# The q, k and v projection of a sparse attention layer: work spread over ScalarE and GpSimd, oscillation multiplied into the rotary tables

## What was changed

A function of its own, `project_qkv_conv`, takes the place of `project_qkv` for this layer. The gain is multiplied into the cosine table; the sine table is multiplied by the gain with its channel pairs swapped, so that the swap matmul can act on the raw projection. ScalarE takes the first tap of q, k and v, all taps of v, the copy of the projection out of PSUM and the first two bf16 casts; GpSimd adds the taps of v. The batches are written out, with an order for each engine; the next batch's rows, transposes and first taps are issued ahead of the last pieces of the one before. There are two more tile buffers for the pieces and a third one for the rotated tile.

```diff
--- before.py
+++ after.py
...
+def project_qkv_conv(core, name, wqkv_dram, qk_dram, v_dram, tables, *, rows, statistics):
+    nc = core.nc
+    with Stage(core, name) as st:
...
+        xrow = st.sb("xrow", [P, TB, D])
+        xt = st.sb("xt", [P, DC, PAD + S])
+        conv = st.sb("conv", [P, 3, DC, S])
+        scaled = st.sb("scaled", [P, DC, S])
+        raw = st.sb("raw", [P, 2, S])
+        turned = st.sb("turned", [P, 3, S])
+        rest = st.sb("rest", [P, S])
+        left = st.sb("left", [P, 2, S])
+        part = st.sb("part", [P, N, 3, S], BF16)
+        vt = st.sb("vt", [P, NH, TB, VW])
+        taps = st.sb("taps", [P, 3, 4])
+        swap = st.sb("swap", [P, P])
+        cos_t, sin_t = st.sb("cos", [P, S]), st.sb("sin", [P, S])
+        gain, gain_sin = st.sb("gain", [P, DC, S]), st.sb("gain_sin", [P, DC, S])
...
+        @block.sync
+        def _(sp):
+            for b in range(B):
+                for n in range(N):
+                    c, which = cw(n)
+                    sp.wait_ge(third_out, b * N + n + 1)
+                    for i in range(3):
+                        sp.dma_start(qk_dram[which, i, b * D + c * P:b * D + (c + 1) * P, :],
+                                     part[:, n, i, :]).then_inc(part_out[n], 16)
+                sp.wait_ge(v_full, b + 1)
+                sp.dma_start(v_dram[b * NH:(b + 1) * NH, :, :].rearrange("h p e -> p h e"),
+                             vt[:].rearrange("p h t e -> p h (t e)")).then_inc(v_out, 16)
+            for sem in part_out:
+                sp.wait_ge(sem, B * 48)
+            sp.wait_ge(v_out, B * 16)
...
+        @block.tensor
+        def _(pe):
+            def transposes(b):
+                for t in range(TB):
+                    n = t // 2
+                    if t % 2 == 0 and n >= 2:
+                        pe.wait_ge(tr_free, b * HT + n - 1)
+                    pe.wait_ge(row_full, b * TB + t + 1)
+                    for c in range(DC):
+                        k0 = (c * 2 + t % 2) * P
+                        last = nc.tensor.transpose(tp[:, n % 2, k0:k0 + P], xrow[:, t, c * P:(c + 1) * P], core.ident[:])
+                    if t % 2:
+                        last.then_inc(tr_full, 1)
+            def project(b, n):
+                c, which = cw(n)
+                if n < 2:
+                    pe.wait_ge(conv_full, b * 2 + which + 1)
+                if b * N + n >= 2:
+                    pe.wait_ge(raw_full, b * N + n - 1)
+                for half in range(2):
+                    for d in range(DC):
+                        k0 = which * D + c * P
+                        last = nc.tensor.matmul(sc[:, n % 2, half * 512:(half + 1) * 512], wqkv[:, d, k0:k0 + P],
+                                                conv[:, which, d, half * 512:(half + 1) * 512],
+                                                start=(d == 0), stop=(d == DC - 1))
+                last.then_inc(sc_full, 1)
+            def swapped(b, n):
+                pe.wait_ge(raw_full, b * N + n + 1)
+                pe.wait_ge(sw_free, DC + b * N + n)
+                for half in range(2):
+                    last = nc.tensor.matmul(sw[:, half * 512:(half + 1) * 512], swap[:],
+                                            raw[:, n % 2, half * 512:(half + 1) * 512], start=True, stop=True)
+                last.then_inc(sw_full, 1)
+            def values(b):
+                pe.wait_ge(scaled_used, 3 * b + 3)
+                for t in range(TB):
+                    n = b * HT + t // 2
+                    if t == 0:
+                        pe.wait_ge(tr_free, min(b + 2, B) * HT)
+                    if t % 2 == 0 and t >= 4:
+                        pe.wait_ge(val_free, n - 1)
+                    for c in range(DC):
+                        last = nc.tensor.matmul(tp[:, n % 2, (t % 2) * D:(t % 2 + 1) * D], conv[:, 2, c, t * P:(t + 1) * P],
+                                                wqkv[:, c, 2 * D:3 * D], start=(c == 0), stop=(c == DC - 1))
+                    if t % 2:
+                        last.then_inc(val_full, 1)
+            transposes(0)
+            for c in range(DC):
+                pe.wait_ge(gain_full, c + 1)
+                if c:
+                    pe.wait_ge(sw_free, c)
+                for half in range(2):
+                    last = nc.tensor.matmul(sw[:, half * 512:(half + 1) * 512], swap[:],
+                                            gain[:, c, half * 512:(half + 1) * 512], start=True, stop=True)
+                last.then_inc(sw_full, 1)
+            for b in range(B):
+                if b:
+                    pe.wait_ge(val_free, b * HT)
+                project(b, 0)
+                project(b, 1)
+                swapped(b, 0)
+                project(b, 2)
+                swapped(b, 1)
+                project(b, 3)
+                swapped(b, 2)
+                swapped(b, 3)
+                if b + 1 < B:
+                    transposes(b + 1)
+                values(b)
+        @block.scalar
+        def _(act):
+            def columns(b):
+                if b:
+                    act.wait_ge(conv_full, b * 2)
+                for n in range(HT):
+                    act.wait_ge(tr_full, b * HT + n + 1)
+                    nc.scalar.activation(xt[:, :, PAD + n * 2 * P:PAD + (n + 1) * 2 * P],
+                                         tp[:, n % 2, :].rearrange("p (c t) -> p c t", c=DC), ACT.Copy).then_inc(tr_free, 1)
+                act.drain()
+                for i in range(2):
+                    if b:
+                        act.wait_ge(sc_full, b * N)
+                    nc.scalar.activation(conv[:, i], xt[:, :, 0:S], ACT.Identity, scale=taps[:, i, 0:1]).then_inc(tap_full, 1)
+            def scale_values(b, j):
+                if j == 0:
+                    if b:
+                        act.wait_ge(val_full, b * HT)
+                    nc.scalar.activation(conv[:, 2], xt[:, :, 0:S], ACT.Identity, scale=taps[:, 2, 0:1])
+                    return
+                if b * 3 + j > 1:
+                    act.wait_ge(scaled_used, b * 3 + j - 1)
+                nc.scalar.activation(scaled[:], xt[:, :, j:j + S], ACT.Identity, scale=taps[:, 2, j:j + 1]).then_inc(scaled_full, 1)
+            def copy_raw(b, n):
+                act.wait_ge(sc_full, b * N + n + 1)
+                if b * N + n >= 2:
+                    act.wait_ge(sw_full, DC + b * N + n - 1)
+                    act.wait_ge(raw_used, b * N + n - 1)
+                nc.scalar.activation(raw[:, n % 2, :], sc[:, n % 2, :], ACT.Copy,
+                                     scale=0.25 if n % 2 == 0 else 1.0).then_inc(raw_full, 1)
+            def first(b, n):
+                act.wait_ge(whole, b * N + n + 1)
+                if b:
+                    act.wait_ge(part_out[n], b * 48)
+                nc.scalar.activation(part[:, n, 0, :], turned[:, (b * N + n) % 3, :], ACT.Copy).then_inc(first_out, 1)
+            def second(b, n):
+                act.wait_ge(less, b * N + n + 1)
+                nc.scalar.activation(part[:, n, 1, :], left[:, n % 2, :], ACT.Copy).then_inc(second_out, 1)
+            def copy_values(b):
+                if b:
+                    act.wait_ge(v_out, b * 16)
+                for n in range(HT):
+                    act.wait_ge(val_full, b * HT + n + 1)
+                    nc.scalar.activation(vt[:, :, 2 * n:2 * n + 2, 0:HD],
+                                         tp[:, n % 2, :].rearrange("p (t h d) -> p h t d", t=2, h=NH),
+                                         ACT.Copy).then_inc(val_free, 1)
+                act.drain().then_inc(v_full, 1)
+            act.wait_ge(ones_set, 1)
+            act.wait_ge(pad_set, 1)
+            for n in range(DC + 1):
+                act.wait_ge(angle_full, n + 1)
+                nc.scalar.activation(wave, rest[:], ACT.Sin).then_inc(wave_full, 1)
+                if n == 0:
+                    columns(0)
+            for b in range(B):
+                scale_values(b, 0)
+                scale_values(b, 1)
+                copy_raw(b, 0)
+                copy_raw(b, 1)
+                scale_values(b, 2)
+                first(b, 0)
+                copy_raw(b, 2)
+                first(b, 1)
+                second(b, 0)
+                scale_values(b, 3)
+                copy_raw(b, 3)
+                first(b, 2)
+                second(b, 1)
+                first(b, 3)
+                second(b, 2)
+                if b + 1 < B:
+                    columns(b + 1)
+                second(b, 3)
+                copy_values(b)
+        @block.gpsimd
+        def _(pool):
+            nc.gpsimd.iota(pos, pattern=[[1, S]], base=0, channel_multiplier=0,
+                           allow_small_or_imprecise_dtypes=True).then_inc(pos_full, 1)
+            nc.gpsimd.memset(vt[:, :, :, HD:VW], 1.0).then_inc(ones_set, 1)
+            for b in range(B):
+                for j in range(1, 4):
+                    pool.wait_ge(scaled_full, b * 3 + j)
```

(159 more changed lines are left out.)

## The program it belongs to

```python
qkv = x @ qkv_w.T
q, k, v = jnp.split(qkv, 3, axis=-1)
q = _dendritic(q, kernel_q)      # out[s] = sum over i of kernel[i] * in[s - 3 + i], four taps along the sequence
k = _dendritic(k, kernel_k)
v = _dendritic(v, kernel_v)
q = _oscillatory(q, pos, gamma_freq, theta_freq, phase)   # x * gain, gain = 0.5 + 0.3 cos(...) + 0.2 cos(...)
k = _oscillatory(k, pos, gamma_freq, theta_freq, phase)   # gain depends on channel and position alone
# 16 heads of 16
q = _rope(q, cosf, sinf)         # (xe * c - xo * sn, xe * sn + xo * c) on pairs of channels
k = _rope(k, cosf, sinf)
scores = jnp.einsum('bhqd,bhkd->bhqk', q, k) * scale      # then causal mask, top 102, softmax, @ v
```

## The kernel as it stood

| | |
|---|---|
| time, median of three runs | 7216.91 us (7216.82 to 7223.69) |
| profiled execution | 7205.72 us, its span 7203.9 us |
| TensorE busy in the span | 5395.3 us (75%) |
| VectorE busy | 4564.6 us (63%) |
| ScalarE busy | 3538.1 us (49%) |
| GpSimd busy | 1694.7 us (24%) |

### Profiler output for the unedited kernel

One profiled execution on the slowest core, in us unless ns is written; L12 is line 12 of the kernel. 1 busy time (PEld: TensorE's weight loads), 2 busy tenths in 40 slices (PEclk: granted clock), 3 DMA queues, 4 the chain that ended last, 5 costly groups with the idle time before them and its releaser, 6 DMA issues. The chain is left out here.

```text
span 7203.9 us, 120927 instructions
## 1 busy us (share of the span) xinstructions
PE 5395.3 (75%) x33824; PEld 3072.4 (43%) x33825; DVE 4564.6 (63%) x10303; ACT 3538.1 (49%) x6857; POOL 1694.7 (24%) x5167
## 2 busy tenths in 40 slices
PE   6789666896799579987945566666676664799878
PEld 3468355683344234435622233333333332344355
DVE  4433388335688557752288788888888876577531
ACT  1012222121366226651200999999999991266512
POOL 0030200312000000000000676677666760000000
PEclk9889888897899779998967678877777776799989
DMA  0043100232444253431012111111111112534310
GB/s 31 0 137 110 40 0 0 88 114 101 105 75 80 61 151 60 79 64 45 6 43 85 33 34 33 32 34 34 32 32 34 34 26 61 152 63 74 68 40 23
DMA packets 321652, 416.88 MB, mean 58 GB/s; under 512 B 61665, under 2 KB 208482, under 8 KB 321058
## 3 DMA queue, kind: packets, MB, share of 16 engines
q1 hardware_dynamic: 308770, 377.19, 21.9%
q0 software_dynamic: 12288, 33.57, 1.5%
HBM read 257.30 MB, written 152.04 MB: 57 GB/s over the span
## 5 line engine op out<-in xcount | busy, mean ns | idle before, releaser
L2173 ACT ACTIVATE attn_b_heads_signs<-attn_b_heads_scores,attn_b_heads_at_now 128x256 bf16<-128x256 f32 (+6 forms) x1792 | 1465.0, 819 | 68.8 <-POOLq L2314 32.8
L1705 ACT ACTIVATE ffn_heads_pt<-ffn_heads_sct 128x1024 f32<-128x1024 f32 (+3 forms) x768 | 588.5, 810 | 354.7 <-PE ffn_heads_sct L1636 271.3
L2065 PE MATMUL attn_b_heads_sc<-attn_b_heads_ka,attn_b_heads_qa 96*128 96x512 bf16 (+3 forms) x768 | 319.0, 499 | 482.5 <-DVE attn_b_heads_scores L2352 384.9
L1758 DVE TENSOR_REDUCE ffn_heads_nmax<-ffn_heads_sc 128x1 f32<-128x512 f32 (+1 forms) x896 | 585.7, 687 | 148.8 <-PE ffn_heads_sc L1610 81.2
L1607 PE MATMUL ffn_heads_sc<-ffn_heads_ks,ffn_heads_qs 96*128 96x512 bf16 (+3 forms) x1536 | 484.4, 344 | 72.2 <-DMA ffn_heads_v<-v_rows 58.1
L2407 DVE MAX8 attn_b_heads_below<-attn_b_heads_sc 128x8 f32<-128x256 f32 (+6 forms) x448 | 371.3, 833 | 122.1 <-issue 80.0
L2352 DVE TENSOR_SCALAR_CACHE_REDUCE attn_b_heads_scores<-attn_b_heads_sc 128x128 f32<-128x128 f32 (+7 forms) x512 | 373.3, 757 | 84.9 <-PE attn_b_heads_sc L2068 72.2
L1632 PE MATMUL ffn_heads_sct<-ffn_heads_qs,ffn_heads_ks 99*128 99x512 bf16 (+3 forms) x1536 | 409.6, 329 | 8.7 <-ACT ffn_heads_pt L1705 7.8
L2384 DVE TENSOR_SCALAR_CACHE_REDUCE attn_b_heads_above<-attn_b_heads_scores,attn_b_heads_below 128x256 bf16<-128x256 f32 (+6 forms) x448 | 363.2, 873 | 42.2 <-POOL attn_b_heads_below L2291 42.2
L1705 ACT ACTIVATE attn_a_heads_pt<-attn_a_heads_sct 128x1024 f32<-128x1024 f32 (+3 forms) x384 | 297.1, 812 | 162.5 <-PE attn_a_heads_sct L1636 122.5
L2191 ACT ACTIVATE attn_b_heads_pt<-attn_b_heads_sct 128x512 f32<-128x512 f32 x576 | 333.9, 592 | 81.2 <-PE attn_b_heads_sct L2119 80.2
(11 more groups left out here) (430 smaller groups left out, 12619.0 us busy)
## 6 DMA issues: line engine op xcount, KB each, us to landing
qk<-ffn_qkv_part SPq DMA_DIRECT2D x96, 256.0 KB, 2.2
ffn_heads_qs<-qk SPq DMA_DIRECT2D x192, 128.0 KB, 4.3
ffn_heads_ks<-qk SPq DMA_DIRECT2D x192, 128.0 KB, 6.5
ffn_xs<-rows_sorted SPq DMA_DIRECT2D x36, 512.0 KB, 4.2
products_sorted<-ffn_y SPq DMA_DIRECT2D x36, 512.0 KB, 3.2
v_rows<-ffn_qkv_vt SPq DMA_DIRECT2D x8, 2048.0 KB, 8.0
ffn_heads_v<-v_rows SPq DMA_DIRECT2D x32, 512.0 KB, 8.5
qk<-attn_a_qkv_part SPq DMA_DIRECT2D x48, 256.0 KB, 2.2
```

The source lines that it names most:

```text
L1705: nc.scalar.activation(pt[:, j % PT, 2 * p:2 * p + 2, 0:nb * P], sct[:, p, :, 0:nb * P], ACT.Exp).then_inc(pt_full, 1)
L1758: last = nc.vector.tensor_reduce(flat[:, first:second + 1:step], sc[:, bank, 0:len(fill) * w].rearrange("p (n k) -> p n k", k=w), AX.X, AL ...
L2065: last = nc.tensor.matmul(sc[:, n % 2, lo:hi], q[:, t * P:(t + 1) * P], k[:, lo:hi], start=True, stop=not has and not more)
L2173: last = nc.scalar.activation(signs[:, OFF[t] - P:OFF[t + 1] - P], scores[:, h % 4, OFF[t]:OFF[t + 1]], ACT.Sign, bias=at_now[:, h % 4, 0, ...
```

## Expected

VectorE was taken to set the projection's pace, busy 63.52 of 70 us; less 22.1 leaves about 41.5, with waits, gaps and some blocking 58 to 60 a batch, 45 us less in four: 7172 us, range 7135 to 7208.

## On the chip

| | before | after |
|---|---|---|
| time, median of 13 runs each, taken in turn | 7212.23 us (7203.79 to 7223.69) | 7233.93 us (7225.86 to 7239.31) |
| profiled execution | 7205.72 us | 7231.32 us |
| its span | 7203.9 us | 7229.6 us |
| VectorE, ScalarE, GpSimd busy | 4564.6, 3538.1, 1694.7 us | 4535.7, 3637.8, 1753.3 us |

What follows compares the result with a forecast made beforehand.

Steps and rivals of the forecast that it cites:

- What leaves VectorE: Projection, per batch: third convolution 9.0 us, two first taps 2.6, eight casts 5.6, four gain products 4.9; 22.1 us in all.
- the forecast for the whole: Four projection batches at 58 to 60 us instead of 70: 45 us less; added table passes offset by rows and copies.
- What comes back as waits: VectorE idle per projection batch: 5.5 us after the second convolution, about 3 behind swaps, about 6 at the batch's end.
- behind the swaps: Projection: four swap matmuls per tile take 3.0 us of TensorE; VectorE idles about 3 us more there.
- some blocking by GpSimd: Projection: unnumbered allowance within 58 to 60 us a batch; GpSimd's three sums per batch allowed 2 to 6 us.
- gaps: Projection: today's 6.5 us of gaps a batch, carried into the 58 to 60 us.
- The way to the other side: Projection: sums of 6 us or more halt VectorE's two-input passes; 18 us per batch return, about 7240 us; slower 0.07.
- The two pages that the prediction named: Trainium skill, for GpSimd's projection sums: 4497 ns per add, and VectorE instructions with two SBUF inputs shut out.

## Afterwards

### Why the prediction was wrong

The main cause of the outcome: GpSimd's twelve additions of 128x2048 f32 held up VectorE's passes over two SBUF operands, and that took back all that the change had taken off VectorE. With the additions alone left out, the projection stage took 305.4 us instead of 356.5 (345.6 before the change). The rest of the loss, 15.7 us, arose in the next stage, whose program is unchanged and lies elsewhere in memory.

**What leaves VectorE was right.** The forecast took 22.1 us a batch off it, from 63.5 of 70 us: the convolution of v, the first taps, the casts, the product with the gain. With the additions left out VectorE was busy 41.4 us a batch, 22.1 less, and the stage was 40.2 us shorter than before the change; the forecast for the whole was 45.

**What comes back as waits was right in kind and near in size.** Forecast were 5.5 us for the second tile's projection and copy, about 3 more behind the swaps, 6 at the end of a batch: 14.5 a batch. With the additions left out the second batch has 3.5, 6.0 and 5.6, 15.1 in all; in the changed kernel it has 5.8, 6.0 and 5.6, 17.4 in all.

**The step that failed: GpSimd's additions had no term in the sum.** The forecast said "some blocking by GpSimd" and put no number to it. It allowed 2 to 6 us for an addition, and one is 4.8 in the mean, but what an addition does to VectorE was priced at nothing, without a reason. ScalarE's order puts the second scaled copy of a batch right behind the copy of a projection and the third right ahead of one, so an addition of 4.50 us meets a VectorE pass over two SBUF operands, which then takes 4.7 to 4.9 us instead of 1.22; the first addition of a batch meets the taps. The twelve additions stretched VectorE's passes by 45.5 us, and leaving them out made the stage 51.1 us shorter, 12.8 a batch. Put into the forecast's sum, that makes the stage 6 us longer than before instead of 45 shorter; it was 10.9 longer.

**Where it was near by luck.** The forecast's own terms, 41.5 of work, 14.5 of waits and 6.5 of gaps, make 62.5 us a batch, and it wrote 58 to 60. With the additions left out a batch took 57.8, because the gaps were 1.4 us and not 6.5, which the forecast did not say. The way to the other side that the prediction named, passes that stand still during the additions, is the one that happened; it had a chance of 0.07. It asked for additions of 6 us or more and 18 us a batch, where 4.8 and 12.8 were measured. That its about 7240 us lies near the measured 7233.93 is partly luck too, for most of the loss arose behind the projection, in a stage that it took as unchanged.

The two pages that the prediction named are borne out here. The Trainium skill (GPSIMD Engine Reference, 3.1 Elementwise) gives 4497 ns for such an addition; eight of the twelve took 4.50 or 4.51 us, the four that began while a tap ran 5.26 to 5.54. The Trainium skill (SBUF — State Buffer, Who interferes with whom) says that a VectorE instruction with two SBUF inputs contends with a GpSimd instruction that reads SBUF, over ports that one of them holds exclusively. The trace agrees: the passes ended about 1.1 us after the addition, and the product with an operand in PSUM, which overlapped the first 0.6 us of one, kept its 1.22 us. The prediction put this sentence beside its sum and left it out of the sum.

**The exchange, tested the other way.** With v's three later taps back on VectorE, without ScalarE's scaled copies and GpSimd's additions for them, the stage took 310.0 us and the kernel 7177.03 us, 0.9954 of the kernel before (0.9937 to 0.9971). Of the 29.7 us of added passes all but some 4 fell into VectorE's wait for copies, which is 16.3 us there and 41.9 with the additions merely left out. So the passes given to GpSimd would have cost the stage 4.6 us on VectorE.

**The rest of the program was not untouched.** The prediction took every other stage as unchanged. The loop over four heads behind the projection took 126.43 us a turn instead of 125.24, 15.5 us over its 13 turns, with the same instructions. This follows the place of the code: the kernel before, with as many idle increments ahead of it as the change adds to each engine, took 126.37 us a turn; the changed kernel, with its later code moved on until it lay whole multiples of 256 instructions from its old place, 125.64, which gives back 11.3 of the 15.7 us. New semaphore numbers alone left it at 125.48, and moving TensorE's code alone left it at 126.43. The trace shows instructions being fetched in every turn, 25 or 26 packets of 8 KB. Whether a fetch that comes late is what costs the time, and on which engine, stays open.

### What to carry to other kernels

Before work goes to GpSimd, list which VectorE passes will run beside it, and give the sum a term for it: here each addition of 4.5 to 5.5 us lengthened VectorE's passes over two SBUF operands by 3.8 us and the stage by 4.3. Work that fits into VectorE's own waits is cheaper left there: the same taps cost the stage 4.6 us on VectorE and 51.1 on GpSimd. Look at the length of single passes after such a change, since the busy share hides it: VectorE was busy 51 us of 70 instead of 63.5, with 11 of the 51 standing still. And where a difference of a few tenths of a per cent remains, cut the span at stage boundaries: here a stage of 2072 us whose program did not change took 14 to 16 us more when its code had moved.

### What the runs showed of the hardware

- A VectorE pass of 128x1024 f32 over two SBUF operands took 4.71 and 4.90 us instead of 1.22 when it began during a GpSimd addition of 4.50 us, and ended 1.1 us after it. A pass with an operand in PSUM that overlapped an addition's first 0.6 us kept its 1.22 us and left the addition at 4.51; additions that began during a tap, which reads two SBUF operands, took 5.26 to 5.54 us.
- The time of a hardware loop of some 2585 instructions on five engines depended by up to 1% on the place of its code (125.2 to 125.6 against 126.2 to 126.4 us a turn); 25 or 26 packets of 8 KB were fetched in each turn.
- Idle semaphore increments took 0.15 us each on TensorE, 0.10 on VectorE, 0.08 on GpSimd, 0.07 on ScalarE and 0.06 on SyncE.
